# A shared expert's rows turned by the DMA engines while they are loaded

### What does this kernel compute?

```python
x = x + xcond(layernorm(x), ctx, ctx, tau, delta, Wq, bq, Wk, bk, Wv, bv, Wo, bo)
n = layernorm(x)
shared = silu(n @ sh_up_w + sh_up_b) @ sh_down_w + sh_down_b
scores = softmax(n @ gate_w.T)
topk_w, topk_i = top_k(scores, 2)              # weights scaled to sum 1
h = silu(einsum('nd,edh->neh', n, up_w) + up_b)
y = einsum('ned,ne->nd', einsum('neh,ehd->ned', h, down_w) + down_b, comb)
return x + y + shared
```

### What does the change do?

SyncE's queue no longer loads the normalised rows as they are: it issues a DMA that turns the 2-byte blocks on the way, from HBM straight into `eT`, which now has three buffers instead of two. The buffers `rows`, the turns on TensorE, their PSUM banks, the copies on ScalarE and two semaphores are gone. A turned load waits until the up product that read its buffer is done, and the up product waits for the load.

```diff
+        NET = 3
+        eT = ffn(NET * D, F16).rearrange("p (i h k t) -> p i h k t", i=NET, h=2, k=KB)
         x1_rows = ffn(NROW * D).rearrange("p (i n) -> p i n", i=NROW)
-        rows = ffn(NROW * D).rearrange("p (i n) -> p i n", i=NROW)
...
-        eT = ffn(2 * D, F16).rearrange("p (i h k t) -> p i h k t", i=2, h=2, k=KB)
...
+        eT_landed = [sem(f"eT_landed{i}") for i in range(NET)]
+        xrows_16 = xrows.bitcast(F16)
...
             def _(sp):
-                for i in range(NROW):
-                    sp.dma_start(rows[:, i, :], xrows[i, :, D:XROW]).then_inc(row_loaded[i], 16)
+                def turn(i, tile):
+
+                    sp.dma_start_transpose(eT[:, i].rearrange("p h k t -> p (h k) t"), tile[:, 2 * D:4 * D]
+                                           ).then_inc(eT_landed[i], 16)
+
+                for i in range(NET):
+                    turn(i, xrows_16[i])
                     if i < 2:
                         sp.dma_start(x1_rows[:, i, :], xrows[i, :, 0:D]).then_inc(x1_loaded[i], 16)
...
-                sp.wait_ge(turned, 1)
-                sp.dma_start(rows[:, 0, :], xrows[NROW, :, D:XROW]).then_inc(row_loaded[0], 16)
...
-                        if t + NROW + 1 < tiles or not last:
-
-                            i = (t + 1) % NROW
-                            sp.wait_ge(turned, b * TI + t + 2)
+                        if t + NET < tiles or not last:
+
+                            sp.wait_ge(up_done, b * TI + t + 1)
                             settled(sp)
-                            sp.dma_start(rows[:, i, :], xrows[bass.ds(b * TI + t + NROW + 1, 1), :, D:XROW]
-                                         .rearrange("o p n -> p (o n)")).then_inc(row_loaded[i], 16)
+                            turn(t % NET, xrows_16[bass.ds(b * TI + t + NET, 1)].rearrange("o p n -> (o p) n"))
...
             def _(act):
-                def turned_out(i, count, up_count=None):
-                    act.wait_ge(turned, count)
-                    if up_count is not None:
-                        act.wait_ge(up_done, up_count)
-                    act.activation(eT[:, i % 2], eturn16_ps[i % 2], ACT.Copy).then_inc(eT_ready, 1)
-
...
-                turned_out(0, 1)
-                turned_out(1, 2)
                 act.wait_ge(softmax_sub, 1)
                 act.activation(shifted, shifted, ACT.Exp).then_inc(softmax_exp, 1)
                 silu(0, 1)
...
-                        if not (last and t >= TI):
-                            turned_out(t, b * TI + t + 3, b * TI + t + 1)
...
             def _(pe):
-                def turn(i, loaded):
-                    pe.wait_ge(row_loaded[i % NROW], loaded)
-                    transposes(pe, eturn16_ps[i % 2], parts(rows[:, i % NROW, :]), KB).then_inc(turned, 1)
-
-                turn(0, 16)
-                turn(1, 16)
-                pe.wait_ge(eT_ready, 1)
+                pe.wait_ge(eT_landed[0], 16)
                 up_product(pe, up_ps[0], 0, 0).then_inc(up_done, 1)
...
-                            pe.wait_ge(eT_ready, n + 2)
+                            pe.wait_ge(eT_landed[(t + 1) % NET], b * 32 + 16 * ((t + 1) // NET + 1))
                             pe.wait_ge(silu_done, n)
-                            up_product(pe, up_ps[(t + 1) % 2], 0, (t + 1) % 2).then_inc(up_done, 1)
-                        if not (last and t >= TI):
-
-                            turn(t + 2, b * 32 + 16 * ((t + 2) // NROW + 1))
+                            up_product(pe, up_ps[(t + 1) % 2], 0, (t + 1) % NET).then_inc(up_done, 1)
```

More of the change, by code:

```diff
@@ L237, in build_program @@
         first_q_ps = (proj_ps, psum[:, 5, :])
-        eturn16_ps = [psum[:, 0 + i, :].bitcast(F16).rearrange("p (h k t) -> p h k t", h=2, k=KB) for i in range(2)]
         up_ps = [psum[:, 2 + i, :] for i in range(2)]
@@ L979, in stage_sems @@
         def stage_sems(tag):
-            names = ("turned", "eT_ready", "up_done", "silu_done", "hhi_done", "hidden_split", "down_done", "y_done")
+            names = ("up_done", "silu_done", "hhi_done", "hidden_split", "down_done", "y_done")
             return [sem(f"{tag}_{n}") for n in names]
@@ L1021, in build_program @@
         TI = 6
-        row_loaded = [sem(f"row_loaded{i}") for i in range(NROW)]
+        eT_landed = [sem(f"eT_landed{i}") for i in range(NET)]
+        xrows_16 = xrows.bitcast(F16)
         x1_loaded = [sem(f"x1_loaded{i}") for i in range(NROW)]
@@ L1025, in build_program @@
         scattered = [sem(f"scattered{i}") for i in range(NROW)]
-        turned, eT_ready, up_done, silu_done, hhi_done, hidden_split, down_done, y_done = stage_sems("shared")
+        up_done, silu_done, hhi_done, hidden_split, down_done, y_done = stage_sems("shared")
         meta_copied = sem("meta_copied")
```

### What does the profiler show before the change?

One profiled execution on the slowest core, in us unless ns is written; L12 is line 12 of the kernel. 1 busy time (PEld: TensorE's weight loads), 2 busy tenths in 40 slices (PEclk: granted clock), 3 DMA queues, 4 the chain that ended last, 5 costly groups with the idle time before them and its releaser, 6 DMA issues. The chain is left out here.

```text
span 1206.5 us, 25872 instructions
## 1 busy us (share of the span) xinstructions
PE 1040.3 (86%) x9194; PEld 700.2 (58%) x9194; DVE 660.3 (55%) x1101; ACT 604.8 (50%) x996; POOL 503.2 (42%) x450
## 2 busy tenths in 40 slices
PE   3988888888888887499999933999999999999993
PEld 3445555545555455277777713776776776776771
DVE  6759998998999877256444410333333333333331
ACT  3366766776767666255444501444444444444440
POOL 3145555554555545315555670233233333233332
PEclk9989999999999999689999976999999999999997
DMA  9003222332222222268999972345455545545543
GB/s 323 1 10 105 89 96 98 99 104 89 88 98 96 88 71 105 76 243 284 359 353 356 345 275 93 64 89 101 83 105 100 91 98 102 95 92 99 91 81 43
DMA packets 73280, 159.19 MB, mean 132 GB/s; under 512 B 9043, under 2 KB 9558, under 8 KB 73046
## 3 DMA queue, kind: packets, MB, share of 16 engines
q1 hardware_dynamic: 51456, 106.36, 25.5%
q0 software_dynamic: 20032, 50.25, 19.4%
q10 hardware_dynamic: 1686, 1.09, 0.3%
HBM read 90.39 MB, written 67.28 MB: 131 GB/s over the span
## 5 line engine op out<-in xcount | busy, mean ns | idle before, releaser
L331 PE MATMUL psum<-arena 128*128 128x256 f16 (+2 forms) x3576 | 594.8, 325 | 0.3
L331 PEld LDWEIGHTS psum<-arena 128*128 (+1 forms) x3576 | 347.7, 98 | 214.3 <-issue 10.2
L323 PE MATMUL psum<-small,arena 128*128 128x128 f16 x2160 | 157.9, 226 | 120.0 <-DMA arena<-sorted_rows 38.7
L1470 POOL DMA_INDIRECT out<-arena x78 | 127.4, 1634 | 312.2 <-DMA out<-arena 193.0
L323 PEld LDWEIGHTS psum<-small,arena 128*128 128x128 f16 x2160 | 133.0, 101 | 146.0 <-DVE arena L768 47.1
L1488 DVE CAST arena<-arena 128x512 f16<-128x512 f32 x78 | 34.0, 436 | 205.5 <-ACT arena L1432 205.5
L1502 DVE SCALAR_TENSOR_TENSOR arena<-psum,arena 128x512 f32<-128x512 f32 x78 | 58.6, 751 | 132.9 <-PE psum L331 99.5
L1445 ACT ACTIVATE arena<-arena 128x512 f32 x78 | 56.2, 721 | 137.5 <-DVE arena L1502 137.5
L1432 ACT ACTIVATE arena<-psum,small 128x256 f32<-128x256 f32 x156 | 65.5, 471 | 109.0 <-PE psum L331 109.0
L557 POOL TENSOR_TENSOR arena<-arena 128x1024 f16<-128x1024 f32 x32 | 68.2, 2131 | 97.6 <-ACT arena L459 97.6
L1422 ACT ACTIVATE arena<-psum 128x1024 f16<-128x1024 f16 x78 | 75.6, 1028 | 45.1 <-PE psum L323 45.1
(11 more groups left out here) (162 smaller groups left out, 1269.9 us busy)
## 6 DMA issues: line engine op xcount, KB each, us to landing
arena<-sorted_rows SPq DMA_DIRECT2D x39, 536.0 KB, 4.9
arena<-in_ffn_w SPq DMA_DIRECT2D x72, 256.0 KB, 3.9
xrows<-arena SPq DMA_DIRECT2D x32, 512.0 KB, 2.6
arena<-xrows SPq DMA_DIRECT2D x64, 256.0 KB, 5.6
arena<-in_x SPq DMA_DIRECT2D x57, 256.0 KB, 3.0
arena<-xrows POOLq DMA_DIRECT2D x32, 256.0 KB, 6.0
out<-arena SPq DMA_DIRECT2D x32, 256.0 KB, 4.7
arena<-in_down_b SPq DMA_DIRECT2D x1, 2304.0 KB, 12.9
```

The lines of the kernel that those rows point to most:

```text
L323: last = eng.transpose(dst[:, h, k, :], src_hi_lo[:, h, k * P:(k + 1) * P], ident)
L331: last = eng.matmul(dst, lhs(a, k), rhs(c, k), start=(n == 0), stop=(n == 3 * KB - 1))
L1470: pool.indirect_dma_start(out=out[:, :], out_offset=bass.IndirectOffsetOnAxis(ap=slot_meta[:, n % NMETA, u, 0:1].bitcast(U32), axis=0), in ...
```

### How long did it take before?

| | before |
|---|---|
| median time | 1206.77 us |
| profiled execution, its own time | 1208.06 us |
| its span | 1206.5 us |
| PE busy | 1040.3 us (86%) |
| VectorE (DVE) busy | 660.3 us (55%) |
| ScalarE (ACT) busy | 604.8 us (50%) |
| GpSimd (POOL) busy | 503.2 us (42%) |
| HBM read, written | 90.39 MB, 67.28 MB |

### Did it help?

Slower: a run takes 1.5% more time than it did.

| | before | after |
|---|---|---|
| median time | 1206.74 us (1205.71 to 1207.64, 4 runs) | 1223.9 us (1221.65 to 1228.43, 4 runs) |
| ratio | | 1.0147, 95% interval 1.0115 to 1.018 |
| profiled execution, its own time | 1208.06 us | 1221.65 us |
| its span | 1206.5 us | 1220.0 us |
| PE busy | 1040.3 us | 1033.6 us |

What follows compares the result with a forecast made beforehand. It took GpSimd's chain of row loads, copies and scatters, on full DMA engines, to bound the stage's end. 1206.8 us plus 12 for turned loads less 3 for earlier routing gave about 1216 us, range 1201 to 1246.

Steps and rivals of the forecast that it cites:

- GpSimd's chain, not TensorE, ends the stage: Shared stage's end: removing 0.61 us of turns per tile, some 19 us, buys nothing before TensorE's 38.70 us wait.
- TensorE without turns asks sooner and crowds GpSimd: Shared stage: TensorE asks sooner for rows, weights and stores, worsening GpSimd's 24 us of waits on full DMA engines.
- a turned load costs the DMA engines more: Row loads: turning doubles a plain load's 0.74 us; 24 tiles add about 18 us, some 12 on GpSimd's chain.
- the sum 1206.8 + 12 - 3: Whole kernel: time before, plus 12 us on GpSimd's chain, less 3 us from earlier routing, about 1216 us.
- the 12: GpSimd's chain: some 12 us of the about 18 us of DMA demand that turned loads add.
- GpSimd's last eight tiles, bound by the issue of its scatters, give nothing back: End of GpSimd's chain: the last eight tiles, with the pads, are bound by issue and recover none of the loss.
- the routing starts earlier: Routing: the softmax's exponent no longer queues behind two copies (5.5 us); 2 to 3 us reach GpSimd's first scatter.
- the forecast's strongest case for the other side: Turned loads cost no more than plain ones and GpSimd scatters 5 us earlier: 1202 us; chance of faster overall 0.24.

### Why was the prediction right about the direction and short on the size?

**The main cause.** The change made the kernel slower, 1223.9 us against 1206.74, because around some of the turned loads the DMA engines slow for some microseconds to two fifths of their rate or less, and GpSimd's chain of row loads and scatters, which ends the stage, has to wait through it. With plain loads in place of the turned ones, and so the turning left out, the same kernel took 1202.92 us; with plain loads cut into packets as small and all but as many it took 1201.08 us. So neither the bytes nor the packets cost it, nor the rest of the change: the turning does. In the trace of the changed kernel there are 2 us stretches at 95 and 143 GB/s with the DMA share near 0.9; between 556 and 676 us the lowest such stretch before the change was at 229, and in the plain kernels at 240 and 232. Behind the slow stretches stand single packets that are stuck: 383 of the 32,768 packets of the turned loads took over 200 ns, up to 2.63 us, against 18 ns at the median, and none of the plain packets of the same size took over 56 ns. Packets of GpSimd's scatters took up to 4.0 us beside them, 0.46 at most before the change.

**That GpSimd's chain, not TensorE, ends the stage: right.** The forecast said that 0.61 us of turns per tile lie in front of a wait of TensorE of 38.70 us and buy nothing. The chain from GpSimd's first scatter to its last grew from 171.5 to 188.8 us, and the routed stage started 14.0 us later in the profiled executions, whose spans differ by 13.5 us (the medians by 17.2). With plain loads TensorE was done 13.4 us earlier than before the change, and GpSimd's chain did not get shorter by it. TensorE did lose its turns, and then waited 32.3 us for turned rows.

**That TensorE without turns asks sooner and crowds GpSimd: wrong.** In the changed kernel TensorE's last shared product starts at 723.93 us, 22.9 us later than before, not sooner. With plain loads it does start sooner, at 687.66 instead of 701.02, and GpSimd's chain is still 171.3 us. Earlier demand costs GpSimd nothing here.

**That a turned load costs the DMA engines more: right, but mis-sized and of another kind.** The forecast took a doubling, which no row showed: 0.74 us more per load, as plain demand, of which 12 us would reach GpSimd. SyncE's queue held the engines 1.08 us longer per turned load than per plain one, 0.74 us longer than per plain load in packets as small. That this equals the guess is luck, for the time lies in the few stuck packets. The chain grew by 17.3 us, as GpSimd's waits for its own loads and scatters went from 26.2 to 42.6 us. Nor is it mainly demand on full engines: with some 19 us of other loads taken away (6.9 MB at 356 GB/s, an estimate), the turned loads still cost 16.4 us against plain ones (21 us with those loads in place). So of the sum 1206.8 + 12 - 3, the 12 is the term that was short: by the medians the turned loads cost 21 us, and the rest of the change gave back 4.

The Trainium skill's page "Advanced Engine Details and Errata", section "X-Bar Transpose (TRN2)", says that transposing DMAs are as fast as regular ones. Beside other traffic this trace disagrees: between 560 and 676 us the engines moved 320 GB/s with turned loads and 367 with plain ones (last column, turned first):

```profile
560.00:676.00 116.00, 101.12 (x1098) 72.50 (x1096) 48.97 (x81) 34.19 (x96) 57.74 (x80) 0.97 1.09 320
```

```profile
560.00:676.00 116.00, 113.81 (x1272) 81.59 (x1271) 58.49 (x94) 41.13 (x116) 65.76 (x89) 1.00 1.01 367
```

**That GpSimd's last eight tiles, bound by the issue of its scatters, give nothing back: right.** From the copy of the eighth-last tile to the last scatter they took 49.0 us before (675.95 to 724.94) and 51.4 us after (688.98 to 740.38).

**That the routing starts earlier: right in kind, 1.9 us instead of 2 to 3.** VectorE's wait of 5.5 us for the softmax's exponent is gone, and GpSimd's first scatter moved from 553.48 to 551.62. With plain loads it moved to 548.23, 5.3 us earlier. The turned kernel is 3.4 us behind that; 1.7 us of it show at the first up product, which started at 513.60 us with turned loads and at 511.89 with plain ones, and the rest was not traced. So the forecast's strongest case for the other side, a turned load as cheap as a plain one and a start 5 us earlier, 1202 us, is what the kernel with plain loads shows: 1202.92. Its condition, that a turned load costs no more, failed, and not its sum.

**Open.** Why some packets of a turned load get stuck was not settled, nor what they wait for; not every turned load brings such a slow stretch. GpSimd's scatters need not be under way: 114 of the 383 slow packets come before 551 us, ahead of the first scatter. The longer issue of a turned load on SyncE's queue (1.91 us at the median against 0.34) was not tested by itself. GpSimd's loads and scatters are not on that queue, and between its first and last scatter GpSimd waits for no transfer of it, so the rows give it no part of the chain's growth. With every second tile turned, the kernel took 1218.31 us (ratio 1.0057 to 1.0157), too wide to tell whether the loss goes with their number.

### What carries over to other kernels?

Before work is moved from an engine with gaps elsewhere to the DMA engines, look for the chain that lives on them: here it was GpSimd's loads and scatters, 26 us of waits before and 42.6 after. A DMA that turns is not to be priced by its bytes or its packets; look at the rate in short stretches, since a mean of 320 GB/s hid stretches of 95. And try the change with the plain transfer in its place: it separates the price of the new transfer (21 us) from the gain of the rest (4 to 6 us) in one run.

### What did the runs show of the hardware?

- Pieces of 256 B in place of 2 KB, 28,672 packets more, changed no time: 1201.08 against 1202.92 us.
- Issuing a turned load holds SyncE's queue far longer than a plain one. In the kernel after, and then in the one with plain loads (ns, least, median, most):

```profile
L1043 SPq DMA_TRANSPOSE arena<-xrows x32: 1240/1906/7512, 509.9 to 700.1; - x32
```

```profile
L1043 SPq DMA_DIRECT2D arena<-xrows x32: 328/338/722, 509.2 to 674.7; - x32
```

- A DMA share near 0.9 can go with 95 GB/s: the share tells that packets were under way, not that data moved.
- A packet of 256 B of a turned load took 18 ns at the median, as a plain one of that size, but 383 of 32,768 took over 200 ns, up to 2.63 us; of the plain ones none took over 56 ns.
